# A vision-transformer kernel on one core: the tap chain placed first, inputs in four buffers and in pieces, ternary weights moved from GpSimd to ScalarE and VectorE, new instruction orders

## The chip, the cores and the metric

The kernel runs on one core of a Trainium2 chip. The core has five engines with instruction streams of their own: TensorE (PE in the rows; PEld is its weight load), VectorE (DVE), ScalarE (ACT), GpSimd (POOL) and SyncE (SP, which only starts transfers here). They meet at semaphores. The metric is the time of one execution on the device in microseconds (us), as a median over runs.

## The reference, cut to what matters

128 images of 16 tokens each (2048 tokens, width 256) pass a patch embedding and two layers; each of the four branches is added to `h`:

```python
h = tok(x) + pos_emb                              # 768 -> 256
h = h + attn0(layernorm(h))   # u, v = silu(z @ W_uv); a causal convolution of v along the 16 tokens; (u * o) @ W_o
h = h + ffn0(layernorm(h))    # z @ U1 @ V1 -> gelu -> @ U2 @ V2
h = h + attn1(layernorm(h))   # 16 heads, scores**4 in place of exp
h = h + ffn1(layernorm(h))    # ternary weights, 8-bit activations
```

Two parts of it matter for the change. The 16 taps per channel of the convolution come from a small network on the positions alone:

```python
r = act(idx @ rpe_in_w)
for i in range(3):
    r = act(_layernorm(r, rpe_ln_g[i], rpe_ln_b[i]) @ rpe_hid_w[i])
t = (r @ rpe_out_w) * gamma ** idx
```

And the three weights of the last branch (256x1024 each) are made ternary on the chip:

```python
scale = 1.0 / jnp.clip(jnp.mean(jnp.abs(w)), 1e-05)
wq = jnp.clip(jnp.round(w * scale), -1.0, 1.0) / scale
```

## The kernel before

The tokens are cut in 8 chunks of 256 (two tiles of 128 rows). A word such as `conva.3` is one step of one chunk. Each engine's stream is a list of such words written out by hand (`PE_TEXT`, `ACT_TEXT`, `DVE_TEXT`, `POOL_TEXT`, `SP_TEXT`); a loop per engine emits the instructions of each word, and every step waits on semaphores for its inputs. Engines work strictly in the order of their list. A number behind a word of `PE_TEXT` names the PSUM bank it writes; `bank_free` waits until that bank's last reader is done.

The steps that the change and the prediction touch:

- Input: `xload.c` (L332, SP) brings chunk c (768 KB) into one of two buffers `xT`. The load of chunk c waits for the patch product of chunk c-2. The weights' transfers stand at fixed places behind `xload.1` and `xload.2` (L335 to L341). ScalarE's queue starts five small transfers (L417 to L419), and `rpe_landed` counts three of them together.
- Patch embedding: `patch.c` and `patchb.c` (L608, PE) are the two halves of chunk c's product, 6 matmuls each (2 records for each f32 matmul in the trace). `embed.c` (L784, L788, L791, DVE) adds the positions and takes the statistics; `rs0.c` (L374, L377, POOL) makes the reciprocal deviation, `z0.c` (L799, DVE) normalises, `turn0.c` (L618, PE) transposes, `v.c` and `u.c` (L568, PE) multiply, and `vs.c`, `us.c` (L423, ACT) apply silu.
- Tap chain: `tap0` (L806), then three rounds of `tstat` (L833, L835, DVE), `tvar` (L364, L367, POOL), `tnorm` (L839 to L843, DVE), `tturn` (L584, PE), `tcopy` (L846, DVE), `tmm` (L590, PE) and `tact` (L435, ACT), and at the end `tturn3`, `tcopy3`, `tmm3` (L593, PE) and `ttaps` (L849, L852, DVE). `tgamma` (L817 to L829, DVE) makes the powers of gamma.
- Convolution: `conva` to `convd` (L885, L888, DVE), four lags each, 32 instructions for a chunk in all, which read `v` and `o` in SBUF; `gateo.c` (L893) multiplies by u; `wo.c` (L560, PE) and `addwo.c` (DVE) follow.
- Ternary weights: `wabs0` to `wabs2` (L441, ACT) sum absolute values, `wsum` (L600, PE) multiplies a tile of ones with the sums, `wmean` (L856, L859, DVE) makes mean and reciprocal, and `tern0` to `tern2` (L389, L391, L393, POOL) run three instructions of 128x2048 each for every weight. The raw weights lie in `q_blocks` and `att_blocks` until then.
- First feed-forward: `u1`, `ffa`, `ffb`, `u2`, `v2` on PE, `low`, `hida`, `hidb` (L467) on ACT, and `addv2.c` on DVE. Behind each `hida` and `hidb` ScalarE waits for its own four instructions and frees the banks by hand.

## Time and profile before

| | |
|---|---|
| median of 3 runs | 379.17 us (378.07 to 381.15) |
| the profiled execution | 383.94 us, of which the span in the trace is 382.1 us |
| mean granted TensorE clock in it | 0.951 |
| PE busy | 324.3 us (85%) |
| DVE busy | 298.9 us (78%) |
| ACT busy | 188.0 us (49%) |
| POOL busy | 127.5 us (33%) |

No engine is busy throughout, so the busy shares alone don't say what bounds the kernel: the span has to be read in stretches. A granted clock of 1.00 is 2.4 GHz and 0.50 is 1.2 GHz. A row of the timeline gives start, duration, engine, line, operation and count of what ran in one piece; what stands in brackets is the engine's idle time before it and what ended that.

### The profile page before, as it was taken

The page shows a single profiled execution, that of the slowest core. Times are in us where ns is not written, and L with a number is a line of the kernel's source. Part 1 is how long each engine was busy: PE and PEld are TensorE (multiplying, and loading weights), DVE is VectorE, ACT ScalarE, POOL GpSimd, SP SyncE. Part 2 cuts the span into 40 slices and gives each one's busy share as a digit, 9 for nine tenths or more (in the row PEclk, how much of TensorE's full clock was granted, in tenths as well). Part 3 has the DMA queues.
Part 4 walks back from the last instruction along what each step waited for, and adds up shares of the span by engine and source line. Part 5 has one row for each costly group of instructions (what it writes and reads, how often), then busy time and mean ns, then how long its engine had stood idle before and what let it go on. Part 6 is the DMA issues. An engine that isn't in the chain of part 4 may idle for free. (4 is left out here: it accounts for less than half of the span.)

```text
span 382.1 us, 7705 instructions
## 1 busy us (share of the span) xinstructions
PE 324.3 (85%) x2832; PEld 253.3 (66%) x2832; DVE 298.9 (78%) x815; ACT 188.0 (49%) x327; POOL 127.5 (33%) x174
## 2 busy tenths in 40 slices
PE   1986999829798999999998987769979899988746
...
DVE  0353299999999936856788998997995897987893
...
GB/s 307 209 377 311 82 1 166 0 0 1 2 1 2 3 0 3 0 4 0 2 3 29 0 2 28 2 1 29 2 3 0 2 1 30 3 2 29 27 1 57
DMA packets 4885, 16.43 MB, mean 43 GB/s; under 512 B 448, under 2 KB 2672, under 8 KB 4464
## 3 DMA queue, kind: packets, MB, share of 16 engines
...
q10 hardware_dynamic: 512, 0.80, 0.6%
q8 instruction: 23, 0.38, 0.4%
...
## 5 line engine op out<-in xcount | busy, mean ns | idle before, releaser
L888 DVE SCALAR_TENSOR_TENSOR o<-v,taps,o 128x64 f32<-128x64 f32 (+14 forms) x240 | 85.1, 426 | 0.0
L608 PE MATMUL banks<-wp_sb,xT 128*128 128x256 f32 x192 | 51.9, 432 | 12.2 <-DMA xT<-in_x 12.2
L608 PEld LDWEIGHTS banks<-wp_sb,xT 128*128 128x128 f32 x192 | 41.3, 220 | 19.4 <-issue 12.8
L374 POOL TENSOR_SCALAR ve<-mv 128x2 f32<-128x2 f32 x32 | 8.4, 262 | 134.1 <-DVE mv L791 133.8
L401 POOL TENSOR_SCALAR q_blocks<-qT,by_part_sb 128x512 f32<-128x512 f32 x32 | 24.4, 778 | 39.3 <-ACT qT L492 39.3
L799 DVE TENSOR_SCALAR z<-h,mv,rstd 128x256 f32<-128x256 f32 x64 | 28.4, 488 | 8.0 <-POOL rstd L377 7.8
L568 PE MATMUL banks<-zT,attn_sb 128*128 128x256 f32 x128 | 30.9, 387 | 0.8 <-issue 0.8
L423 ACT ACTIVATE zT<-banks 128x512 f32<-128x512 f32 x24 | 14.0, 594 | 34.7 <-PE banks L618 33.1
L568 PE MATMUL banks<-zT,mixer_sb 128*128 128x256 f32 x128 | 30.1, 383 | 0.8 <-issue 0.8
L410 POOL TENSOR_SCALAR att_blocks<-att,by_part_sb 128x512 f32<-128x512 f32 x32 | 23.1, 741 | 15.7 <-issue 10.0
L540 ACT ACTIVATE gated<-banks,qs 128x512 f32<-128x512 f32 x32 | 21.8, 684 | 12.3 <-PE banks L744 12.2
L383 POOL TENSOR_TENSOR h<-h,by_row_sb 128x512 f32<-128x512 f32 x16 | 23.3, 1454 | 11.6 <-DVE z L799 11.6
L568 PEld LDWEIGHTS banks<-zT,attn_sb 128*128 128x128 f32 x128 | 23.3, 190 | 5.6 <-issue 2.9
L618 PE MATMUL banks<-by_part_sb,z 128*128 128x128 f32 x96 | 16.1, 292 | 12.9 <-DVE z L799 12.9
L467 ACT ACTIVATE hid<-banks,by_part_sb 128x256 f32<-128x256 f32 x64 | 25.0, 476 | 3.3 <-PE banks L643 3.1
L568 PEld LDWEIGHTS banks<-zT,mixer_sb 128*128 128x128 f32 x128 | 23.8, 190 | 4.2 <-issue 1.0
L788 DVE BATCH_NORM_STATS2 stats<-h 128x6 f32<-128x256 f32 x64 | 24.1, 418 | 1.1
L784 DVE TENSOR_TENSOR h<-banks,h 128x512 f32<-128x512 f32 x24 | 16.4, 684 | 10.1 <-PE banks L560 9.9
L377 POOL TENSOR_TENSOR rstd<-ve,half_pow 128x2 f32<-128x2 f32 x32 | 23.2, 724 | 2.7
L975 DVE TENSOR_TENSOR gated<-gated,banks 128x512 f32<-128x512 f32 x32 | 20.8, 677 | 3.3 <-ACT gated L540 3.3
L618 PEld LDWEIGHTS banks<-by_part_sb,z 128*128 128x128 f32 x96 | 11.7, 149 | 17.4 <-DVE z L799 15.9
L655 PE MATMUL banks<-hid,lowrank_sb 128*64 128x256 f32 x128 | 18.4, 408 | 4.8 <-ACTq L471 2.6
(147 smaller groups left out, 689.1 us busy)
## 6 DMA issues: line engine op xcount, KB each, us to landing
...
```

What stands on the lines that cost most here:

```text
L377: pool.tensor_tensor(rstd[g][:, :], ve[g][:, :], half_pow[:, :], ALU.pow).then_inc(rstd_ready[n], 1)
L383: pool.tensor_tensor(h[g][:, :, :], h[g][:, :, :], bias[:, None, :].to_broadcast([P, TT, HID]), ALU.add).then_inc(biased[n], 1)
L401: ins = pool.tensor_scalar(q_blocks[:, :, g, :], qT[b][:, :, :], image_sb[:, g:g + 1], 1.0, ALU.mult, ALU.mult)
L410: ins = pool.tensor_scalar(att_blocks[:, :, g, :], att[b][:, :, :], image_sb[:, g:g + 1], 1.0, ALU.mult, ALU.mult)
L467: act.activation(hid[:, f, :].rearrange("p (t s) -> p t s", t=TT), banks.both(src, c)[:, :, n * P:(n + 1) * P], ACT.Gelu_apprx_tanh, bias= ...
L540: act.activation(gated[b][:, t, n * HALF:(n + 1) * HALF], banks.at(GATE[i], c, 0), ACT.Silu, scale=qs[b][:, 2, t:t + 1]).then_inc(banks.ou ...
L568: ins = pe.matmul(banks.at(op, c)[:, n * CHUNK:(n + 1) * CHUNK], weights[:, ct, first + n * P:first + (n + 1) * P], src[:, ct, :], start=( ...
L608: ins = pe.matmul(banks.at("patch", c)[:, t * HID:(t + 1) * HID], xT[c % XT_BUFS][:, k, tok(t)], wp_sb[:, k, :], start=(k == 0), stop=(k = ...
L618: ins = pe.transpose(banks.at(op, c)[:, ct * CHUNK + t * P:ct * CHUNK + (t + 1) * P], z[n][c % Z_BUFS[n]][:, t, ct * P:(ct + 1) * P], id_s ...
L788: link(vec.bn_stats(stats[g][:, t, :], h[g][:, t, :]))
L799: return [vec.tensor_scalar(slot[:, t, :], h[g][:, t, :], mv[g][:, t, 0:1], rstd[g][:, t:t + 1], ALU.subtract, ALU.mult) for t in range(TT)]
L888: link(vec.scalar_tensor_tensor(dst[:, :, lag:], src[:, :, 0:SEQ - lag], tap, dst[:, :, lag:], ALU.mult, ALU.add))
```

## The change

1. **Inputs.** Four `xT` buffers in place of two; the third and fourth share storage with `gated`. Chunk 0 and the patch weights come in three pieces each (256 KB a piece), and PE waits for each pair of pieces. The other transfers are words of `SP_TEXT`; the two `by_row` transfers move from ScalarE's queue to SP's. `rpe_landed` and `mlp_landed`, and the landing of the raw weights, are split, so that each step waits for what it reads.
2. **Tap chain.** In all lists its steps move forward; `tap0` and the first round no longer wait for `by_part`. `tsilu` stands ahead of `tdecay`.
3. **Products of ones.** Seven 128x128 matmuls of a tile of ones stand first on PE; the tile is now the first thing that POOL writes.
4. **Ternary weights.** `tern0` to `tern2` leave POOL. For each weight ScalarE scales and adds the rounding constant (`ta`), DVE clips (`tb`), and ScalarE subtracts the constant and casts (`tern`). `wabs` writes its unused output to `att_blocks` and waits for the gate and up weights only (the third for the down weights).
5. **Banks.** ScalarE no longer waits for itself and frees banks after `hida`/`hidb`; PE waits on `hid_ready` instead.
6. **New orders** in all five lists, and new bank numbers.

The diff, cut to its core (of the lists only the starts):

```diff
-H_BUFS, XT_BUFS = 5, 2
+H_BUFS, XT_BUFS = 5, 4
 ACT_TEXT = """
-    tdecay.0 tsilu.0 tact0.0 zt0.0 zt0.1 tact1.0 vs.0 tact2.0 wabs0.0 us.0 wabs1.0 vs.1 wabs2.0 zt0.2 zt0.3 us.1
+    tsilu.0 tdecay.0 tact0.0 zt0.0 wabs0.0 tact1.0 wabs1.0 vs.0 wabs2.0 us.0 zt0.1 ta0.0 tact2.0 ta1.0 us.1
+    ta2.0 zt0.2 vs.1 tern0.0 tern1.0 vs.2 us.2 tern2.0 zt1.0 low.0 zt0.3 zt1.1 hida.0 low.1 us.3 vs.3 hidb.0
 SP_TEXT = """
-    xload.0 xload.1 xload.2 xload.3 xload.4 xload.5 xload.6 xload.7 store.0 store.1 store.2 store.3 store.4
+    xload.0 lrest.0 lmix.0 lposb.0 xload.1 xload.2 llow.0 lraw.0 ldown.0 xload.3 xload.4 xload.5 lattn.0 xload.6
...
+        xT = [sb(f"xT{i}", [P, PK, CHUNK])[:, :, :] for i in range(2)]
+        xT += [flat2(gated[i][:, :, :])[:, 0:PK * CHUNK].rearrange("p (k t) -> p k t", t=CHUNK) for i in range(2)]
...
+                if op == "xload" and c == 0:
+
+                    for i in range(3):
+                        sp.dma_start(wp_sb[:, 2 * i:2 * i + 2, :], w_patch[:, 2 * i:2 * i + 2, :]).then_inc(first_landed[i], 16)
+                        sp.dma_start(xT[0][:, 2 * i:2 * i + 2, :], x[0, :, 2 * i:2 * i + 2, :]).then_inc(first_landed[i], 16)
...
-                elif op.startswith("tern"):
-                    n = int(op[-1])
-                    w = raw[TERNARY[n]]
-                    pool.wait_ge(tern_mean, 1)
-                    pool.tensor_scalar(w, w, winv[:, n:n + 1], ROUND, ALU.mult, ALU.add).then_inc(tern_step, 1)
-                    pool.wait_ge(tern_step, 2 * n + 1)
-                    pool.tensor_scalar(w, w, ROUND + 1.0, ROUND - 1.0, ALU.min, ALU.max).then_inc(tern_step, 1)
-                    pool.wait_ge(tern_step, 2 * n + 2)
-                    pool.tensor_scalar(tern[TERNARY[n]], w, -ROUND, 1.0, ALU.add, ALU.mult).then_inc(tern_done, 1)
...
+                elif op.startswith("ta"):
+                    n = int(op[-1])
+                    w = raw[TERNARY[n]]
+                    act.wait_ge(tern_mean, 1)
+                    act.activation(w, w, ACT.Copy, bias=ROUND, scale=winv[:, n:n + 1]).then_inc(tern_scaled, 1)
+                elif op.startswith("tern"):
+                    n = int(op[-1])
+                    act.wait_ge(tern_clipped, n + 1)
+                    act.activation(tern[TERNARY[n]], raw[TERNARY[n]], ACT.Copy, bias=-ROUND).then_inc(tern_done, 1)
...
-                    act.wait_ge(hid_ready, FF * c + 4 * (group + 1))
-                    act.sem_inc(banks.out_of(src, c, 0), 1)
-                    act.sem_inc(banks.out_of(src, c, 1), 1)
...
+            pe.wait_ge(cleared, 1)
+            for _ in range(7):
+                pe.matmul(banks.at("patch", 0)[:, 0:P], ones[:, :], ones[:, :], start=True, stop=True)
...
+                elif op.startswith("tb"):
+                    n = int(op[-1])
+                    w = raw[TERNARY[n]]
+                    vec.wait_ge(tern_scaled, n + 1)
+                    vec.tensor_scalar(w, w, ROUND + 1.0, ROUND - 1.0, ALU.min, ALU.max).then_inc(tern_clipped, 1)
```

PE, the start of its stream, before (three halves of patch products, 18 matmuls, stand ahead of the first transpose of the tap chain, `rz`; the product with `rhT` is `tmm`):

```order
L608 MATMUL banks<-wp_sb,xT 128x256 x18
L584 MATMUL banks<-by_part_sb,rz 32x16
L608 MATMUL banks<-wp_sb,xT 128x256 x6
L590 MATMUL banks<-rpe_w_sb,rhT 16x32
L608 MATMUL banks<-wp_sb,xT 128x256 x6
L618 MATMUL banks<-by_part_sb,z_0 128x128 x4
L584 MATMUL banks<-by_part_sb,rz 32x16
```

The same place of the change:

```order
L597 MATMUL banks<-ones 128x128 x7
L637 MATMUL banks<-wp_sb,xT 128x256 x6
L610 MATMUL banks<-by_part_sb,rz 32x16
L637 MATMUL banks<-wp_sb,xT 128x256 x6
L617 MATMUL banks<-rpe_w_sb,rhT 16x32
L637 MATMUL banks<-wp_sb,xT 128x256 x6
L637 MATMUL banks<-wp_sb,gated 128x256 x6
L647 MATMUL banks<-by_part_sb,z_0 128x128 x4
L610 MATMUL banks<-by_part_sb,rz 32x16
```

One half of chunk 0 is now ahead of the first transpose and one behind it, and no more than one further half stands ahead of the first `tmm`.

POOL, behind the statistics of chunk 3, before (`ve` and `rstd` are one `rs` step; the 128x2048 rows are `tern0` and `tern1`):

```order
L374 TENSOR_SCALAR ve<-mv 128x2
L377 TENSOR_TENSOR rstd<-ve,half_pow 128x2
L389 TENSOR_SCALAR q_blocks<-q_blocks,winv 128x2048
L391 TENSOR_SCALAR q_blocks<-q_blocks 128x2048
L393 TENSOR_SCALAR wg_q<-q_blocks 128x2048
L374 TENSOR_SCALAR ve<-mv 128x2
L377 TENSOR_TENSOR rstd<-ve,half_pow 128x2
L389 TENSOR_SCALAR q_blocks<-q_blocks,winv 128x2048
L391 TENSOR_SCALAR q_blocks<-q_blocks 128x2048
L393 TENSOR_SCALAR wu_q<-q_blocks 128x2048
```

DVE, the end of the tap chain and the start of the convolution, in the change:

```order
L814 TENSOR_TENSOR h<-banks,by_row_sb 128x512
L818 BN_STATS stats<-h 128x6 x2
L821 BN_AGGR mv<-stats 128x2 x2
L886 TENSOR_SCALAR wmean<-banks 128x3
L889 RECIPROCAL winv<-wmean 128x3
L876 COPY rhT<-banks 32x16
L829 TENSOR_SCALAR z_0<-h,mv,rstd 128x256 x2
L894 TENSOR_SCALAR q_blocks<-q_blocks 128x2048
L876 COPY rhT<-banks 32x16
L894 TENSOR_SCALAR q_blocks<-q_blocks 128x2048
L879 COPY taps<-banks 128x32
L882 TENSOR_TENSOR taps<-taps,gamma 128x32
```

On POOL nothing takes the place of the 128x2048 rows. On DVE two of the three clips (L894) and the weights' mean stand ahead of the taps; before, `wmean` stood behind seven of the eight convolution steps of chunks 0 and 1.

## Rows read from the trace of the kernel before

**Rows 1.** The page: busy tenths in 40 slices of 9.55 us.

```profile
PE   1986999829798999999998987769979899988746
...
DVE  0353299999999936856788998997995897987893
```

**Rows 2.** Windows of four stretches: length, busy us (instructions) by engine, clock, DMA.

```profile
core 0: us, PE busy (x) PEld busy (x) DVE busy (x) ACT busy (x) POOL busy (x), PEclk, DMA share, GB/s
0.00:49.20 49.20, 36.97 (x151) 29.40 (x152) 15.62 (x65) 10.09 (x17) 11.07 (x29) 0.93 0.64 250
49.20:107.50 58.30, 46.42 (x250) 38.09 (x250) 58.03 (x147) 12.63 (x24) 23.73 (x17) 0.91 0.09 28
107.50:200.00 92.50, 89.52 (x988) 71.08 (x985) 69.48 (x192) 63.14 (x119) 41.44 (x55) 1.00 0.01 2
200.00:382.10 182.10, 151.34 (x1455) 114.72 (x1452) 155.73 (x414) 102.16 (x168) 51.28 (x73) 0.94 0.04 13
```

**Rows 3.** Timeline of all engines: the tap chain, with patch.3 and u.0 in it.

```profile
18.61 0.19 PE L584 MATMUL banks<-by_part_sb,rz 16*32 16x16 f32 x1
...
24.00 0.17 DVE L833 BATCH_NORM_STATS2 rstats<-rh 16x6 f32<-16x32 f32 x1
...
26.41 0.17 PE L584 MATMUL banks<-by_part_sb,rz 16*32 16x16 f32 x1
...
34.89 5.46 PE L608 MATMUL banks<-wp_sb,xT 128*128 128x256 f32 x12 [3.05 <-DMA xT<-in_x]
...
41.10 0.19 PE L584 MATMUL banks<-by_part_sb,rz 16*32 16x16 f32 x1
...
44.16 1.99 PE L568 MATMUL banks<-zT,mixer_sb 128*128 128x256 f32 x8
```

**Rows 4.** Timeline, DVE: embed.3, z0.3, the convolution's start, and addv2.0.

```profile
44.60 0.69 DVE L784 TENSOR_TENSOR h<-banks,by_row_sb 128x512 f32<-128x512 f32 x1 [3.11 <-PE banks L608]
...
46.11 0.25 DVE L791 BATCH_NORM_AGGREGATE mv<-stats 128x2 f32<-128x6 f32 x2
...
47.56 0.73 DVE L799 TENSOR_SCALAR z<-h,mv,rstd 128x256 f32<-128x256 f32 x2 [1.09 <-POOL rstd L377]
...
49.23 0.61 DVE L885 TENSOR_SCALAR o<-v,taps 128x256 f32<-128x256 f32 x2
...
52.47 12.32 DVE L888 SCALAR_TENSOR_TENSOR o<-v,taps,o 128x240 f32<-128x240 f32 x46
...
107.48 0.67 DVE L784 TENSOR_TENSOR h<-banks,h 128x512 f32<-128x512 f32 x1
```

**Rows 5.** Windows: convolution of chunks 0 and 1; three stretches with POOL on ternary weights.

```profile
49.20:64.70 15.50, 15.50 (x75) 13.71 (x74) 15.47 (x57) 3.31 (x5) 0.00 (x0) 1.00 0.28 87
65.10:71.60 6.50, 6.50 (x31) 5.74 (x31) 6.50 (x7) 1.19 (x2) 6.18 (x3) 1.00 0.04 15
77.10:83.70 6.60, 1.81 (x9) 1.25 (x7) 6.60 (x6) 0.00 (x0) 6.33 (x3) 0.87 0.00 0
97.70:103.70 6.00, 4.40 (x36) 3.06 (x34) 6.00 (x4) 4.68 (x11) 5.76 (x3) 1.00 0.00 0
```

**Rows 6.** Timeline, DVE: the convolution pieces that lie in those stretches.

```profile
65.58 6.45 DVE L888 SCALAR_TENSOR_TENSOR o<-v,taps,o 128x64 f32<-128x64 f32 x8
...
76.36 9.59 DVE L888 SCALAR_TENSOR_TENSOR o<-v,taps,o 128x240 f32<-128x240 f32 x14
...
96.43 8.58 DVE L888 SCALAR_TENSOR_TENSOR o<-v,taps,o 128x192 f32<-128x192 f32 x8
```

**Rows 7.** Timeline, DVE: the same pieces of a later chunk.

```profile
219.49 2.27 DVE L888 SCALAR_TENSOR_TENSOR o<-v,taps,o 128x240 f32<-128x240 f32 x6
...
222.33 2.52 DVE L888 SCALAR_TENSOR_TENSOR o<-v,taps,o 128x192 f32<-128x192 f32 x8
...
227.93 1.48 DVE L888 SCALAR_TENSOR_TENSOR o<-v,taps,o 128x64 f32<-128x64 f32 x8
```

**Rows 8.** Windows of the head: its first transfers, and transfers in full flow.

```profile
0.00:3.00 3.00, 0.00 (x0) 0.00 (x0) 0.00 (x0) 0.00 (x0) 2.47 (x11) 1.00 0.38 98
3.00:14.00 11.00, 6.27 (x16) 5.10 (x17) 3.03 (x20) 3.00 (x4) 3.15 (x7) 1.00 1.02 405
```

**Rows 9.** Windows of patch products (L608): from 7.7 us, and at 41.2 us.

```profile
7.70:13.50 5.80, 5.77 (x14) 4.64 (x15) 1.00 1.02 409
...
41.20:44.00 2.80, 2.78 (x12) 2.20 (x12) 1.00 0.00 0
```

**Rows 10.** Groups by line, ACT: busy us, mean ns of one.

```profile
L467 ACT ACT_TABLE_LOAD x5 | 6.4, 1283 | 6.4 <-PE banks L643 6.4
...
L441 ACT ACTIVATE gated<-q_blocks 128x2048 f32<-128x2048 f32 x2 | 3.8, 1892 | 0.0
```

**Rows 11.** Source view, min/median/max ns: L995 works on 128x1024, L980 on 128x2048.

```profile
L995 DVE TENSOR_SCALAR gated<-gated,qs x16: 721/748/1182, 194.3 to 373.8; 128x1024 f32<-128x1024 f32 x16
L980 DVE TENSOR_REDUCE qs<-gated x8: 2276/2283/2287, 190.2 to 369.3; 128x2 f32<-128x2048 f32 x8
```

More of the change, by code:

```diff
@@ L51 @@
 PE_TEXT = """
-    patch.0:0 patch.1:1 patchb.0 tturn0.0:2 patchb.1 tmm0.0 patch.2:3 turn0.0:4 tturn1.0 turn0.1:5 patchb.2
-    tmm1.0 v.0:6 patch.3:7 turn0.2:0 tturn2.0 patchb.3 tmm2.0 u.0:1 tturn3.0 v.1:4 tmm3.0 turn0.3:5 u.1:3
-    patch.4:6 wsum.0:7 patch.5:1 patchb.4 patchb.5 v.2:2 v.3:4 u.2:0 wo.0:5 u.3:3 patch.6:7 wo.1:2 patchb.6
-    turn1.0:0 patch.7:4 u1.0:6 patchb.7 ffa.0:56 ffb.0:23 turn1.1:0 u2.0:5 u1.1:6 wo.2:0 u2b.0 turn0.4:2 v2.0:3
-    ffa.1:56 v.4:2 u.4:0 ffb.1:56 wo.3:3 turn1.2:2 u2.1:0 turn2.0:5 u2b.1 k.0:6 u1.2:2 q.0:5 v2.1:0 vv.0:3
@@ L72 @@
-    t4b.6:7 t4a.7:5 t4b.7:6 db.6 da.7:0 db.7
+    patch.0:0 tturn0.0:1 patchb.0 tmm0.0 patch.1:2 patch.2:3 turn0.0:4 tturn1.0 patchb.1 tmm1.0 v.0:5 u.0:6
+    patchb.2 tturn2.0 turn0.1:7 wsum.0:0 patch.3:4 tmm2.0 u.1:2 tturn3.0 v.1:5 tmm3.0 turn0.2:6 patchb.3 u.2:7
+    v.2:3 patch.4:0 patch.5:2 patchb.4 patchb.5 patch.6:1 wo.0:6 wo.1:5 patchb.6 patch.7:3 turn1.0:7 patchb.7
+    u1.0:4 turn0.3:6 turn1.1:5 ffa.0:67 u1.1:4 u.3:5 v.3:0 ffb.0:67 u2.0:4 wo.2:5 turn0.4:0 u2b.0 ffa.1:67
+    v2.0:0 ffb.1:45 u2.1:6 u.4:7 u2b.1 turn1.2:4 v.4:5 v2.1:0 turn2.0:7 u1.2:6 wo.3:4 k.0:5 ffa.2:67 q.0:0
```

203 lines of the change are left out of this document (111 added, 92 removed).

## The prediction

> **What bounds the kernel now.** The busy shares name no engine, so I read the span in stretches. In the page's slices [rows 1] the digits of DVE are low up to the fifth slice, then 9 in seven slices running, while PE has 7, 8, 2 and 8 in the seventh to tenth. The windows [rows 2] put numbers to it. Up to 49.2 us DVE is busy for 15.6 us only. From 49.2 to 107.5 us it is busy for 58.0 of 58.3 us: here DVE is the bound, and PE has 11.9 us idle. From 107.5 to 200 us PE is busy for 89.5 of 92.5 us and DVE for 69.5: PE is the bound. After 200 us neither is: PE has 30.8 us idle and DVE 26.4. So two questions decide: when can DVE start on the convolution, and what does it spend its 58 us on?
>
> *The start.* It is the end of the tap chain, at 49.23 us [rows 4]. A round of that chain is short: from its statistics to its transpose 2.4 us (24.00 to 26.41 us) [rows 3]. But its transposes run at 18.6, 26.4 and 41.1 us [rows 3], since they stand behind patch products. The third waits for patch.3, which waits 3.05 us for its input and then takes 5.46 us at the low clock.
>
> *The 58 us.* Two chunks of convolution run in 49.23 to 64.79 us [rows 4], 15.5 us with nothing on POOL [rows 5]. Later pieces are far slower. The timeline shows three pieces with 6.45, 9.59 and 8.58 us [rows 6] whose instructions (64 to 16 columns; 240 to 144; 192 to 144) take 1.48, 2.27 + 2.52 = 4.79 and 2.52 us elsewhere [rows 7]. The excess is 4.97 + 4.80 + 6.06 = 15.8 us. Just there POOL runs its nine ternary instructions, 6.18, 6.33 and 5.76 us in the three windows [rows 5]. DVE counts as busy all the while, so no idle column shows this loss. The Trainium skill (SBUF — State Buffer, Who interferes with whom) has a rule: a DVE instruction with two SBUF inputs contends with a GpSimd instruction that reads SBUF, by an exclusive lock. The trace agrees, with those 15.8 us.
>
> **The change part by part.**
>
> *Head.* Transfers bring 405 GB/s in full flow [rows 8], about 0.4 MB each us, and 98 GB/s over the first 3 us, some 0.3 MB (with 0.7 us for landing, my estimate). Counted in the new order of the queue: the three pairs of chunk 0 are there by about 7.5 us, x.1 at 13, x.2 at 15, the gate and up weights (7.3 MB in all by then) at 21, the down weights at 24, x.3 at 26. A half of a patch product takes 2.8 us at the full clock: 12 records in 2.78 us [rows 9]. PE then goes: patch.0 and patchb.0 to about 12 us, patch.1 and patch.2 to 18.6, turn0.0 and the second tap transpose at 19.4, patchb.1 to 22.4, tmm1, v.0 and u.0 (2.0 us each [rows 3]) to 26.6, patchb.2 and the third transpose at 29.5, turn0.1 and wsum to 30.5, patch.3 to 33.3, u.1, the last transpose at 35.5, v.1 to 37.6, tmm3 to 38.3. The taps follow: the convolution starts at 39.0 in place of 49.2 us. ScalarE stands close behind: wabs0 (1.9 us [rows 10]) waits for the gate weights at 21 us and is ahead of tact1, which PE allows at 22.5; tact2 comes behind ta0 at about 33.5, as PE's tmm2 does. **Gain 10.2 us.**
>
> *What DVE still owes.* At the start of the convolution embed.3 and z0.3 were done before and are not now: 1.76 + 0.73 us [rows 4], **loss 2.5 us**. Two of the three clips `tb` lie ahead of the taps where DVE waits anyway; the third is behind them. No row has a clip of 128x2048. Bounds: the quickest 128x1024 TENSOR_SCALAR takes 0.72 us, so at least 1.25 us for twice that; at most 2.28 us, as the reduction of 128x2048 [rows 11]. It is the same kind of instruction as the first, so I take 1.25: **loss 1.3 us** (to 2.3).
>
> *POOL.* Its nine instructions go and what they hold up with them: **gain 15.8 us**. ScalarE takes six instead, 1.9 us each by wabs [rows 10], 11.3 us; it is busy for 12.6 of 58.3 us in that stretch [rows 2], and its steps that convolution needs (v, u of the next chunk) stand among them with slack of a whole chunk of convolution. Taken as 0; if each stood in the path it would be 11.3. Here the same rule of the Trainium skill (SBUF — State Buffer, Who interferes with whom) speaks against the change: a TENSOR_SCALAR of DVE in its 2-port mode locks GpSimd out as well, so the clips could hold up `rs`. Three of them would be 3.8 us by my 1.25, on POOL, which is idle there; the sum would not change.
>
> *PE as the next bound.* Without the losses DVE would come 10.2 + 15.8 - 2.5 - 1.3 = 22.2 us earlier. PE must keep up. From 49.2 to 107.5 us it was busy for 46.4 us [rows 2], of which some 3 us are the low clock of that stretch (mean 0.91), and it has about 1.5 us more to do, as its head did less: 45 us. From 39 us on that reaches 84 us, against 107.5 for addv2.0 [rows 4], so PE alone would allow 23.5. With both engines nearly full they wait for each other. Going through the new order by the same durations, I find DVE waiting twice: 2.6 us ahead of addwo.0 (wo.0 stands behind five halves of patch products) and 2.5 us ahead of conva.3 (v.3 stands behind ffa.0 and u.3, and ScalarE has a table load of 1.28 us [rows 10] on either side). I put the loss at 4.7 us: addv2.0 at about 88 to 91 us. **Net gain 17.5 us.**
>
> *After it.* The work is the same, PE is the bound up to 200 us, and the new lists are another arrangement with as many steps. ScalarE's list changes 17 times between functions of different tables, before 12 times: five loads more, 6.4 us [rows 10] on an engine with 80 us idle behind 200 us [rows 2]. Taken as 0, up to 6.4. The wait that ScalarE loses behind `hida` and `hidb` is worth little either way. The products of ones run while PE waits for its first input. Rows [rows 9] show 14 records in 5.8 us from 7.7 us and 12 in 2.8 us later, both with a granted clock of 1.00 in the row: the early ones ran at half the pace. If the ones end that, it saves up to 2.9 us, but chunk 0 now waits for its pieces and for x.1 anyway: 0.
>
> **Sum.** Span 382.1 - 17.5 = 364.6 us, so the profiled execution 383.9 - 17.5 = 366.4 us. That execution was 4.8 us above the median of the runs; against the median the sum is 379.2 - 17.5 = **361.7 us**.
>
> **The rivals.**
>
> *R1, the middle pays it back.* The 15.8 us at POOL's cost are real, but PE, or ScalarE with its 11.3 us and five loads, takes over as the bound soon, and only the head and a part remain. For it: PE has just 11.9 us idle in the DVE-bound stretch. Against it: the count above gives PE 45 us of work in 49. Least gain by it: 10.2 - 2.5 - 2.3 = 5.4, most 13: 366 to 374 us, middle 369.
>
> *R2, the new order uses the room behind 200 us too.* PE's 30.8 us idle there are the largest reserve. For it: POOL is free, more work of later chunks can be pulled forward. Against it: nothing that the diff shows shortens that part. A quarter of that reserve, 8 us: 353 us.
>
> *R3, no gain.* The transfers land as before in effect and DVE meets as many stalls by POOL's other work (`rs`, `bias`): within 4 us of 379.
>
> *R4, slower.* ScalarE's queue: wabs0 stands ahead of tact1 and waits for the gate weights. If these 7.3 MB came at less than 405 GB/s, the chain would slip by the same time. It decides once it eats 17.5 us, weights at 39 us in place of 21, that is 195 GB/s; each us beyond is one above 379, and at 170 GB/s it is about 384 us. Eleven us of transfers at 405 GB/s [rows 8] speak against it.
>
> **How the numbers follow.** Forecast (gain of 13 to 22 us, 357 to 366) 0.47; R1 0.26; R2 0.19; R3 0.04; R4 0.04. The range, 352 to 371, holds the forecast, most of R1 and R2, and leaves out about 2 in 10. A change of 1% (3.8 us) is about what a measurement of this kernel can tell from none. Faster by over 1%: 0.47 + 0.26 + 0.19 and a part of R3 out, 0.92; within 1% 0.05; slower 0.03.
>
> **What would show it.** The convolution's first row at 39 us (37 to 42); no piece of eight convolution instructions above 3 us before addv2.0; the clip near 1.25 us; addv2.0 at 88 to 91 us; PE busy for over 90% from 40 to 90 us. The forecast is wrong if tact1 comes after 25 us, if PE idles more than 6 us between 40 and 90 us, or if PE and DVE both idle more behind addv2.0 than the 34 and 49 us of before [rows 2].

## The result, and the profile after

| | before | after |
|---|---|---|
| median of 4 runs each | 380.16 us (378.07 to 383.85) | 351.26 us (350.30 to 352.16) |
| ratio, 95% interval | | 0.9256 (0.920 to 0.9313) |
| profiled execution, its span | 383.94 us, 382.1 us | 351.17 us, 349.4 us |
| mean granted clock in it | 0.951 | 0.985 |

Against the 379.17 us of the prediction the gain is 27.9 us in place of 17.5, and 351.26 us lies just below the range's low end of 352. The page's slices, of 8.74 us now, answer to [rows 1]:

```profile
PE   7899999999998999789899989797999999998735
...
DVE  4435899999999747549799999899999859988993
```

From the fifth to the twelfth slice both engines stand at 8 or 9: the 8 and 2 that PE had in the eighth and ninth slices have gone.

I cut the trace at two rows: the first instruction of the convolution, and the row at which the prediction's sum ends. The second needs a correction. [rows 4] and the prediction call the row at 107.48 us of before `addv2.0`, but it is `addwo.2`. Before's list runs `convc.3 addwo.2 convd.3 addv2.0`, and its DVE timeline has the steps in that order, with `addv2.0` at 110.50 us:

```profile
105.57 1.98 DVE L888 SCALAR_TENSOR_TENSOR o<-v,taps,o 128x128 f32<-128x128 f32 x8
107.48 0.67 DVE L784 TENSOR_TENSOR h<-banks,h 128x512 f32<-128x512 f32 x1
...
109.14 1.44 DVE L888 SCALAR_TENSOR_TENSOR o<-v,taps,o 128x64 f32<-128x64 f32 x8
110.50 0.68 DVE L784 TENSOR_TENSOR h<-banks,h 128x512 f32<-128x512 f32 x1
```

In the change's list `addv2.0` stands ahead of `convc.3` and `convd.3`, and its row is at 83.71 us. So 107.48 and 83.71 us are different steps, but DVE has nearly the same amount of work behind each, 605 and 608 instructions. I keep them as the second cut, because the prediction's sum ends there, and give the cut at `addv2.0` beside it where it changes a reading. First the windows of after (length, busy us of PE, PEld, DVE, ACT, POOL, clock, DMA share, GB/s):

```profile
0.00:37.10 37.10, 33.70 (x159) 27.17 (x160) 17.47 (x63) 18.95 (x22) 10.01 (x27) 1.00 0.88 353
37.10:83.70 46.60, 46.04 (x275) 38.42 (x275) 46.06 (x149) 20.39 (x31) 10.65 (x12) 1.00 0.06 18
83.70:349.40 265.70, 237.03 (x2420) 179.63 (x2416) 226.19 (x608) 166.26 (x286) 91.58 (x126) 0.98 0.03 9
```

[rows 2] has the first two of these stretches of before. Its third, cut at `addwo.2` and then at `addv2.0`:

```profile
107.50:382.10 274.60, 240.87 (x2440) 185.80 (x2436) 225.20 (x605) 165.30 (x287) 92.72 (x128) 0.96 0.03 9
110.50:382.10 271.60, 237.87 (x2415) 183.16 (x2413) 222.27 (x592) 163.57 (x283) 91.78 (x126) 0.96 0.03 9
```

So the span of 382.1 us lost 12.1 us ahead of the convolution (49.2 to 37.1), 11.7 us in the middle (58.3 to 46.6) and 8.9 us behind the second cut (274.6 to 265.7). Together that is 32.7 us; 4.8 of them are the distance of before's profiled execution from its median (383.94 against 379.17 us), which leaves the 27.9. With `addv2.0` as the cut in both kernels the middle lost 14.7 us (61.3 to 46.6) and the stretch behind it 5.9 us (271.6 to 265.7), although after has 16 more DVE instructions behind `addv2.0` than before has.

The timeline of after, PE, at its start: the products of ones, the first piece of chunk 0, the wait for chunk 1's input, the last two transposes of the tap chain, which answer to [rows 3], and four halves of patch products that abut.

```profile
0.98 3.36 PE L597 MATMUL banks<-ones 128*128 128x128 f32 x14 [0.98 <-POOL half_pow L374]
4.42 1.13 PE L637 MATMUL banks<-wp_sb,xT 128*128 128x256 f32 x4
...
13.21 2.86 PE L637 MATMUL banks<-wp_sb,xT 128*128 128x256 f32 x12 [1.22 <-DMA xT<-in_x]
...
28.33 0.19 PE L610 MATMUL banks<-by_part_sb,rz 16*32 16x16 f32 x1
...
33.93 0.19 PE L610 MATMUL banks<-by_part_sb,rh 16*32 16x16 f32 x1
...
43.05 10.52 PE L637 MATMUL banks<-wp_sb,xT 128*128 128x256 f32 x48
```

ScalarE in the same timeline, `wabs0` with `tact1` behind it:

```profile
21.11 1.91 ACT L454 ACTIVATE att_blocks<-q_blocks 128x2048 f32<-128x2048 f32 x1 [1.37 <-DMA q_blocks<-in_w_gate_up]
...
23.01 0.17 ACT L448 ACTIVATE rh<-banks 16x32 f32<-16x32 f32 x1
```

And DVE, which answers to [rows 4] and [rows 6]: the start of the convolution, `addwo.0`, `z0.3` (64.74), a piece of eight, and `addv2.0`.

```profile
37.07 0.62 DVE L920 TENSOR_SCALAR o<-v,taps 128x256 f32<-128x256 f32 x2
...
58.12 0.66 DVE L814 TENSOR_TENSOR h<-banks,h 128x512 f32<-128x512 f32 x1
...
64.74 1.69 DVE L829 TENSOR_SCALAR z<-h,mv,rstd 128x256 f32<-128x256 f32 x2
66.35 2.51 DVE L923 SCALAR_TENSOR_TENSOR o<-v,taps,o 128x192 f32<-128x192 f32 x8
...
83.71 0.68 DVE L814 TENSOR_TENSOR h<-banks,h 128x512 f32<-128x512 f32 x1
```

The reader sees no idle time ahead of `addwo.0` or `addv2.0`, and 2.51 us for a piece that took 8.58 in [rows 6].

### The profile page after: what moved, and what is told of

The parts are those of the page before. It is cut to its first block and busy times, and to the rows that moved or that the text cites. A ratio compares the mean times of both kernels' runs of the same rounds, so it can differ in the third digit from the quotient of the medians.

```text
span 349.4 us, 7727 instructions
## 1 busy us (share of the span) xinstructions
PE 316.8 (91%) x2846; PEld 245.2 (70%) x2846; DVE 289.7 (83%) x818; ACT 205.6 (59%) x338; POOL 112.2 (32%) x165
## 5 line engine op out<-in xcount | busy, mean ns | idle before, releaser
L923 DVE SCALAR_TENSOR_TENSOR o<-v,taps,o 128x192 f32<-128x192 f32 (+14 forms) x240 | 71.0, 365 | 0.0
L406 POOL TENSOR_TENSOR h<-h,by_row_sb 128x512 f32<-128x512 f32 x16 | 26.1, 1631 | 22.6 <-DVE z L829 22.6
L424 POOL TENSOR_SCALAR att_blocks<-att,by_part_sb 128x512 f32<-128x512 f32 x32 | 22.5, 721 | 28.7 <-issue 18.5
L589 PE MATMUL banks<-zT,attn_sb 128*128 128x256 f32 x128 | 31.2, 387 | 0.0
L829 DVE TENSOR_SCALAR z<-h,mv,rstd 128x256 f32<-128x256 f32 x64 | 27.1, 464 | 4.7 <-POOL rstd L400 4.1
L589 PE MATMUL banks<-zT,mixer_sb 128*128 128x256 f32 x128 | 30.6, 385 | 0.0
L436 ACT ACTIVATE zT<-banks 128x512 f32<-128x512 f32 x24 | 14.4, 600 | 24.0 <-PE banks L647 23.5
L589 PEld LDWEIGHTS banks<-zT,attn_sb 128*128 128x128 f32 x128 | 23.5, 190 | 4.5 <-issue 0.8
L589 PEld LDWEIGHTS banks<-zT,mixer_sb 128*128 128x128 f32 x128 | 23.6, 190 | 4.1 <-issue 1.1
L436 ACT ACTIVATE gated_qT<-banks 128x1024 bf16<-128x1024 f16 x16 | 16.1, 1024 | 16.8 <-PE banks L784 16.8
L637 PE MATMUL banks<-wp_sb,xT 128*128 128x256 f32 x96 | 22.5, 386 | 2.4 <-DMA xT<-in_x 2.3
L542 ACT ACTIVATE att_blocks<-att,by_part_sb 128x512 f32<-128x512 f32 x32 | 20.5, 718 | 3.3 <-PE banks L748 2.9
L774 PE MATMUL banks<-wg_q,xqT 128*128 128x512 bf16 x64 | 19.5, 386 | 3.1 <-issue 1.6
L637 PE MATMUL banks<-wp_sb,gated 128*128 128x256 f32 x96 | 21.9, 380 | 0.0
```

The lines of the kernel that those rows point to most:

```text
L406: pool.tensor_tensor(h[g][:, :, :], h[g][:, :, :], bias[:, None, :].to_broadcast([P, TT, HID]), ALU.add).then_inc(biased[n], 1)
L436: act.activation(dst, src, func, **how).then_inc(banks.out_of(op, c), 1)
L542: ins = act.activation(att_blocks[:, :, g, :], att[b][:, :, :], ACT.Copy, scale=image_sb[:, g:g + 1])
L589: ins = pe.matmul(banks.at(op, c)[:, n * CHUNK:(n + 1) * CHUNK], weights[:, ct, first + n * P:first + (n + 1) * P], src[:, ct, :], start=( ...
L637: ins = pe.matmul(banks.at("patch", c)[:, t * HID:(t + 1) * HID], xT[c % XT_BUFS][:, k, tok(t)], wp_sb[:, k, :], start=(k == 0), stop=(k = ...
L829: return [vec.tensor_scalar(slot[:, t, :], h[g][:, t, :], mv[g][:, t, 0:1], rstd[g][:, t:t + 1], ALU.subtract, ALU.mult) for t in range(TT)]
```

## The experiments

The change was timed beside a median of 380.2 us for the kernel before, the experiments in four sets beside 380.8 (1 to 4), 381.0 (5, 6, 8, 9), 379.9 (7, 10, 11) and 379.7 us (12). Two kernels of different sets that are 1 us apart are not told apart by their medians; their traces show where each stands.

**1. Ternary weights off POOL, in the kernel before.** The words `ta`, `tb` and `tern` of the change in the old lists, nothing else.

```diff
-    vs.2 us.2 vs.3 us.3 zt1.0
+    vs.2 us.2 ta0.0 ta1.0 vs.3 us.3 ta2.0 tern0.0 tern1.0 tern2.0 zt1.0
...
-    posb.0 tvar0.0 rs0.0 rs0.1 tvar1.0 rs0.2 tvar2.0 rs0.3 tern0.0 rs1.0 tern1.0 rs1.1 bias0.0 rs0.4 bias0.1
-    tern2.0 rs1.2
+    posb.0 tvar0.0 rs0.0 rs0.1 tvar1.0 rs0.2 tvar2.0 rs0.3 rs1.0 rs1.1 bias0.0 rs0.4 bias0.1
+    rs1.2
```

> The kernel before with one part of the change only: the ternary weights move from GpSimd to ScalarE (six instructions, behind us.2 and vs.3) and DVE (three clips); all other orders and the inputs stay. Theory A (GpSimd's nine instructions hold up DVE, which is the bound from 49 us on): the three pieces of convolution fall from 6.45, 9.59 and 8.58 us to about 1.5, 4.8 and 2.5 us (15.8 us), the clips cost 3.7 us, so addv2.0 starts about 12 us earlier (95 us in place of 107.5) and the time falls by 9 to 12 us, to 368 to 371 us. Theory B (PE takes over at once, since it has 11.9 us idle there and much is in its queue): the pieces get shorter, but the time falls by less than 4 us.

Measured: 371.86 us, ratio 0.9806 (0.9728 to 0.9885). DVE's timeline:

```profile
65.72 1.47 DVE L894 SCALAR_TENSOR_TENSOR o<-v,taps,o 128x64 f32<-128x64 f32 x8
69.57 1.23 DVE L865 TENSOR_SCALAR q_blocks<-q_blocks 128x2048 f32<-128x2048 f32 x1 [2.38 <-ACT q_blocks L439]
...
79.57 2.52 DVE L894 SCALAR_TENSOR_TENSOR o<-v,taps,o 128x192 f32<-128x192 f32 x8
...
100.06 0.69 DVE L785 TENSOR_TENSOR h<-banks,h 128x512 f32<-128x512 f32 x1 [1.41 <-PE banks L561]
```

The piece that took 6.45 us [rows 6] takes 1.47, the clean rate of [rows 7]. The last row is `addwo.2` (`addv2.0` follows at 103.10 us). Both come 7.4 us earlier than in before, where theory A had about 12: 15.8 less three clips (3.7), a wait of 2.38 us for ScalarE's first scaled weight and 1.41 for PE is 8.3, and 0.9 us are not accounted for. The time fell by 9.0 us beside the 380.8 of its set, the low end of A's 9 to 12. The term of POOL stands, and what it costs elsewhere is seen.

**2. The old orders with all the new code.** The change with the lists and banks of before, into which only the words of the ternary steps are put as in experiment 1.

```diff
 PE_TEXT, ACT_TEXT, DVE_TEXT, POOL_TEXT   (of the change)
-    the new orders and bank numbers
+    the orders and bank numbers of experiment 1
```

> The changed kernel's code (four input buffers and pieces, products of ones, ternary weights on ScalarE and VectorE, banks freed by hid_ready, the new transfer list), but with the orders and bank numbers of the kernel before on PE, ScalarE, VectorE and GpSimd (the ternary steps put in behind us.2 and vs.3, and in the convolution). So the tap chain stays where it was in PE's list. Theory A (the new orders give the gain that I did not forecast, both in the head and behind addv2.0): 362 to 367 us, with the convolution starting near 43 us and 272 to 276 us from addv2.0 to the end, as before. Theory B (the gain behind addv2.0 comes from the code: banks, waits, ScalarE): 352 to 357 us, with 264 to 268 us from addv2.0 to the end.

Measured: 369.15 us, ratio 0.9726 (0.9645 to 0.9807). Both theories missed the time: the code alone brings 11.7 us and the new orders, on top of it, 17.9. Theory A's 272 to 276 us behind the cut came true (272.1), its start at 43 us did not (45.54). The windows, cut at the convolution's start and at `addwo.2` (94.89 us); the last one is cut at `addv2.0` (97.93 us):

```profile
0.00:45.50 45.50, 37.47 (x165) 29.87 (x166) 16.98 (x65) 10.09 (x17) 11.05 (x29) 0.92 0.77 305
45.50:94.90 49.40, 42.63 (x230) 35.47 (x230) 46.67 (x151) 22.52 (x29) 5.45 (x8) 0.97 0.00 1
94.90:367.00 272.10, 237.76 (x2444) 183.86 (x2456) 224.56 (x604) 165.43 (x289) 93.02 (x128) 0.98 0.03 9
97.90:367.00 269.10, 234.76 (x2425) 181.90 (x2434) 221.63 (x592) 164.44 (x287) 92.08 (x126) 0.98 0.03 9
```

The new orders take 8.4 us from the first stretch (45.5 to 37.1), 2.8 from the middle (49.4 to 46.6) and 6.4 from the last (272.1 to 265.7). Cut at `addv2.0` they take 5.8 from the middle (52.4 to 46.6) and 3.4 from the last (269.1 to 265.7). In the last stretch PE is busy for 237.8 (by the later cut 234.8) and 237.0 us, so its work is nearly the same. Its idle time falls from 34.3 us, by either cut, to 28.7 us.

**3. Ternary weights back on POOL, in the changed kernel.** `ta` and `tb` go, `tern0` to `tern2` stand on POOL behind `rs0.2`, with the three instructions of before.

```diff
-    tvar0.0 posb.0 rs0.0 tvar1.0 rs0.1 tvar2.0 rs0.2 rs0.3
+    tvar0.0 posb.0 rs0.0 tvar1.0 rs0.1 tvar2.0 rs0.2 tern0.0 tern1.0 tern2.0 rs0.3
```

> The changed kernel with the ternary weights back on GpSimd, all nine instructions behind rs0.2, where GpSimd has nothing else to do until 58 us; the six steps of ScalarE and the three clips of VectorE are gone. Theory A (port): GpSimd runs from 30.5 to about 50 us, of which some 13 us beside the convolution of chunks 0 and 1; DVE's pieces there grow by 10 to 12 us, less 1.2 us for the clip that it no longer does, and the time is 9 to 11 us longer, 360 to 362 us. Theory B (PE is the bound in that stretch of the changed kernel, being busy for 49.4 of 50 us, and DVE has slack): at most 4 us longer, 355 us.

Measured: 363.12 us, 11.9 more than the change. DVE's timeline at the start of the convolution:

```profile
37.24 4.00 DVE L914 TENSOR_SCALAR o<-v,taps 128x256 f32<-128x256 f32 x2
41.16 8.95 DVE L917 SCALAR_TENSOR_TENSOR o<-v,taps,o 128x240 f32<-128x240 f32 x6
```

The convolution starts as early as in the change, and its first eight instructions take 12.8 us in place of 2.7. The stretch behind `addv2.0` (95.53 us) is 265.7 us again. Theory A holds, a little above its 9 to 11 us.

**4. The disputed cost by itself: POOL reads.** The changed kernel with a memset and nine more instructions on POOL, which read and write `hid`; it is not in use yet, and only `hida.0` waits for them.

```diff
+                elif op == "extra":
+                    pool.wait_ge(tern_mean, 1)
+                    spare = flat2(hid[:, :, :])
+                    pool.memset(spare, 0.5).then_inc(extra_step, 1)
+                    for i in range(9):
+                        pool.wait_ge(extra_step, i + 1)
+                        pool.tensor_scalar(spare, spare, 1.0, 0.5, ALU.min, ALU.max).then_inc(extra_step, 1)
```

> The changed kernel with nothing taken away: GpSimd gets nine further instructions of 128x2048 that read and write a tile which is unused until hida.0, behind rs0.2, and one memset ahead of them. Nothing waits for them but hida.0 at 72 us. Theory A (port): the convolution of chunks 0 and 1 takes 10 to 13 us longer than 15.7 us though it needs nothing from GpSimd. Theory B (DVE was slow for another reason, such as PE's or ScalarE's traffic): it stays within 1 us.

Measured: 367.03 us in a single run, 15.8 more than the change, for instructions whose result nothing uses. Timeline, POOL and DVE:

```profile
33.37 19.70 POOL L415 TENSOR_SCALAR hid<-hid 128x2048 f32<-128x2048 f32 x9
```

```profile
41.20 4.02 DVE L930 TENSOR_SCALAR o<-v,taps 128x256 f32<-128x256 f32 x2
45.15 8.87 DVE L933 SCALAR_TENSOR_TENSOR o<-v,taps,o 128x240 f32<-128x240 f32 x6
```

The first eight instructions take 10.0 us longer than in the change. The convolution also starts 4.1 us later: ahead of it `z0.2` takes 3.77 us in place of 0.86, and the second clip 2.83 in place of 1.23. DVE takes nothing from these POOL instructions and doesn't wait for them, so the cost is contention, not a dependence.

**5. The same with writes only.** Nine memsets of 128x2048 in place of the reading instructions.

```diff
+                    for i in range(9):
+                        pool.memset(spare, 0.5).then_inc(extra_step, 1)
+                        pool.wait_ge(extra_step, i + 1)
```

> The changed kernel with nine more instructions on POOL, behind the statistics of chunk 2, each a memset of 128x2048 into storage that is not in use yet; they write and read nothing, only hida.0 waits for them, and the output is unchanged. The kernel with nine reading instructions of that shape at that place took 15.8 us more than the changed kernel and had pieces of 4.02 us (2 convolution instructions) and 8.87 us (6). Theory A (only reads on POOL's side hold DVE up, as the rule that the prediction cites says): convolution pieces beside the memsets at the clean rate (2 in about 0.7 us, 6 in about 2.3), 350 to 353 us. Theory B (any long POOL instruction holds DVE up): pieces as with the reads, about 1.5 to 2 us each instruction, and 5 to 15 us more, 356 to 366 us.

Measured: 361.48 us in a single run, 10.2 more than the change. POOL and DVE:

```profile
31.60 18.76 POOL L413 MEMSET hid<- 128x2048 f32 x9
```

```profile
41.44 3.42 DVE L929 TENSOR_SCALAR o<-v,taps 128x256 f32<-128x256 f32 x2
44.78 2.25 DVE L932 SCALAR_TENSOR_TENSOR o<-v,taps,o 128x240 f32<-128x240 f32 x6
46.96 3.55 DVE L929 TENSOR_SCALAR o<-v,taps 128x256 f32<-128x256 f32 x2
```

Each theory was half right. The instruction with two SBUF inputs runs at its clean rate beside memsets (six in 2.25 us), and the one with a single input does not: two take 3.4 to 3.6 us in place of 0.62. Both clips were held up too (2.90 and 2.82 us for 1.23), and `z0.2` (3.68). A kind of instruction that I had left out of the expectation carries the 10 us: the rule that it names speaks of instructions with two SBUF inputs, and theory A stretched it over `tensor_scalar`.

The Trainium skill (SBUF — State Buffer, Who interferes with whom) has both halves: an instruction of DVE with two SBUF inputs meets only a GpSimd instruction that reads, and a `tensor_scalar` in its 2-port mode meets any. The traces of experiments 4 and 5 agree, with 8.87 us against 2.25 for six of the first kind, and about 4.0 against 3.4 us for two of the second. POOL is held up in its turn. In experiment 5 the two memsets that ran into the clips took 2.76 and 2.77 us, where the others took 1.8. In experiment 4 the first clip ran at its clean rate (1.21 us), and the POOL instruction that started with it took 2.95 us in place of 1.9.

**6. ScalarE's waits behind `hida` and `hidb` put back (part 5 undone).**

```diff
+                    act.wait_ge(hid_ready, FF * c + 4 * (group + 1))
+                    act.sem_inc(banks.out_of(src, c, 0), 1)
+                    act.sem_inc(banks.out_of(src, c, 1), 1)
...
-                    if last and last[0] in ("ffa", "ffb"):
-                        pe.wait_ge(hid_ready, FF * last[1] + (4 if last[0] == "ffa" else 8))
```

> The changed kernel with its part 5 undone alone: behind each hida and hidb ScalarE again waits for its own four instructions and frees the two banks by hand, and PE waits for the banks by count. Orders, buffers and everything else stay. With the old orders the code parts together left the stretch behind addv2.0 2.5 us shorter (274.6 to 272.1 us), and nothing tells yet which of them. Theory A (the prediction's term, 'worth little either way'): the same time within 1.5 us, 350 to 353 us. Theory B (the waits are worth the 2.5 us and more, since ScalarE's next step starts sooner in 14 places behind addv2.0): 353.5 to 357 us, with ScalarE's idle time behind hida and hidb put down to itself.

Measured: 352.46 us, ratio to before 0.926 (0.9215 to 0.9306) where the change has 0.9256. That lies in theory A's range and is not told apart from nothing.

**7. Part 5 alone, in the kernel before.** The same edit the other way round.

```diff
-                    act.wait_ge(hid_ready, FF * c + 4 * (group + 1))
-                    act.sem_inc(banks.out_of(src, c, 0), 1)
-                    act.sem_inc(banks.out_of(src, c, 1), 1)
```

> The kernel before with part 5 of the change alone: ScalarE no longer waits for its own four instructions behind hida and hidb, and PE waits on their count instead. The changed kernel with these waits put back took 352.46 in place of 351.26 us. Theory A (the waits are worth about as much in the old orders): 1 to 2.5 us below the kernel before, 378.5 to 380, and that is part of the 2.5 us by which the stretch behind addv2.0 was shorter with the new code in the old orders. Theory B (in the old orders with their 34 us of PE idle time the waits lie off the path): within 1 us of the kernel before.

Measured: 379.66 us over 10 runs, beside 379.93 over 17 of before, ratio 0.9975 (0.9931 to 1.0019). Theory B. Its stretch behind `addwo.2` (106.53 to 378.1 us) is 271.6 us, that behind `addv2.0` (109.56 us) 268.5 us.

**8. No products of ones.**

```diff
-            pe.wait_ge(cleared, 1)
-            for _ in range(7):
-                pe.matmul(banks.at("patch", 0)[:, 0:P], ones[:, :], ones[:, :], start=True, stop=True)
```

> The changed kernel without the seven products of ones at the start of PE. Theory A (the ones end the early half pace of the first patch products): patch.0 and patchb.0 run 6 records at half the pace, about 2.5 to 3 us later; the convolution starts 0 to 3 us later than 37.1 us, 351 to 354 us, and less than 1 us of it where PE waits for pieces anyway. Theory B (the half pace ends by itself or lies in waits for the transfers): no row differs by more than 0.5 us, 350.5 to 352 us.

Measured: 352.54 us, ratio 0.9262 (0.921 to 0.9314). PE:

```profile
4.43 2.07 PE L634 MATMUL banks<-wp_sb,xT 128*128 128x256 f32 x4 [4.43 <-DMA xT<-in_x]
6.82 3.58 PE L634 MATMUL banks<-wp_sb,xT 128*128 128x256 f32 x8 [0.32 <-DMA xT<-in_x]
...
13.57 2.86 PE L634 MATMUL banks<-wp_sb,xT 128*128 128x256 f32 x12
```

The ones do end a half pace, in most executions: 12 records take 5.65 us without them, and four take 1.13 us with them (in experiment 6, which has the ones too, the first four still took 2.07 us). But `patchb.0`, later by 1.5 us, only uses up the 1.22 us that PE waited for chunk 1's input, and the convolution starts at 37.44 in place of 37.07 us. The product of chunk 1 shows it: 13.57 against 13.21 us. The prediction's 0 was near enough, for its reason.

**9. Two input buffers.**

```diff
-H_BUFS, XT_BUFS = 5, 4
+H_BUFS, XT_BUFS = 5, 2
```

> The changed kernel with two input buffers in place of four, all else as it is: the load of chunk 2 waits for patchb.0 and that of chunk 3 for patchb.1, and the transfers queued behind them wait too. Theory A (four buffers carry a good part of the earlier start): in the changed order the weights stand behind chunk 2's input, so wabs0, wsum and tact1 come later; patchb.0 ends at 11.8 us, about when the queue reaches chunk 2, so this costs 0 to 1 us, and chunk 3's load waits for patchb.1 at 22 us, still ahead of patch.3 at about 30: 351 to 353 us. Theory B (the buffers matter): the queue stands still for several us, the gate and up weights come 3 us later or more, the convolution starts at 40 us or later, 354 to 358 us.

Measured: 355.29 us, ratio 0.934 (0.9282 to 0.9397). PE, then DVE:

```profile
56.32 2.83 PE L637 MATMUL banks<-wp_sb,xT 128*128 128x256 f32 x12 [2.12 <-DMA xT<-in_x]
```

```profile
60.92 0.69 DVE L814 TENSOR_TENSOR h<-banks,h 128x512 f32<-128x512 f32 x1 [2.08 <-PE banks L581]
```

The time is theory B's, but the cost is not in the head, where either theory had put it (start at 37.70 us). It is in the middle: `patch.6` waits for a load that itself waits for chunk 4's product, `wo.0` stands behind `patch.6`, and `addwo.0` waits 2.08 us. The middle takes 2.3 us more (48.9), the start comes 0.6 us later and the last stretch takes 1.0 more: four buffers are worth some 4 us, mostly because PE is full in the middle. This is also the wait of 2.6 us that the prediction had expected ahead of `addwo.0`: PE makes that date with nothing to spare, and misses it as soon as it loses 2 us.

**10 to 12. Small changes of order in the head,** to see whether what the start gains is kept. First `tact1` ahead of `wabs0` and `tact2` ahead of `ta0`:

```diff
-    tsilu.0 tdecay.0 tact0.0 zt0.0 wabs0.0 tact1.0 wabs1.0 vs.0 wabs2.0 us.0 zt0.1 ta0.0 tact2.0 ta1.0 us.1
+    tsilu.0 tdecay.0 tact0.0 zt0.0 tact1.0 wabs0.0 wabs1.0 vs.0 wabs2.0 us.0 zt0.1 tact2.0 ta0.0 ta1.0 us.1
```

> The changed kernel with two pairs of words swapped in ScalarE's list: tact1 ahead of wabs0 and tact2 ahead of ta0. In the changed kernel's trace wabs0 waits for the gate and up weights to 21.11 us and holds tact1 up to 23.01 us, although its product (tmm1) ends at 22.16 us. Theory A (the tap chain still sets the convolution's start): tact1 at 22.2 us, but its statistics and transpose are in time anyway for a PE stream whose third transpose stands at 28.3 us behind products, so only what waits behind tmm2 moves: convolution start 0 to 0.8 us earlier, 350 to 351.5 us. Theory B (the prediction's rival of ScalarE's queue: tact1 behind wabs0 is on the path in full): 0.9 us earlier, and wsum, wmean and the clips no later, 350 us or below.

Then also the mixer weights behind chunk 2's input:

```diff
-    xload.0 lrest.0 lmix.0 lposb.0 xload.1 xload.2 llow.0
+    xload.0 lrest.0 lposb.0 xload.1 xload.2 lmix.0 llow.0
```

> As the kernel with tact1 and tact2 first, and SyncE starts the mixer weights (768 KB) behind the input of chunk 2 in place of ahead of the position rows and of chunk 1's input. They are first read at 22.1 us. In the changed kernel's trace PE waits 1.22 us for chunk 1's input and DVE's embed.0 waits 2.22 us for the position rows. 768 KB are 1.9 us at the 405 GB/s that the trace of before shows, so both come up to 1.9 us earlier. Theory A (transfers still set PE's pace in the head): PE's 1.22 us wait goes, the chain and the convolution's start come 1.2 to 2 us earlier than 37.1 us, 348.5 to 350 us. Theory B (PE then waits for chunk 2 or the chain's other steps instead, or the tail gives it back): the start moves but the time stays within 1 us of 351.3.

And the same with `tact2` behind `ta0` again:

> The changed kernel with tact1 ahead of wabs0 and with the mixer weights behind chunk 2's input, but tact2 behind ta0 as in the changed kernel. With tact2 ahead of ta0 the first clip waited 1.9 us more for ScalarE and the copy tcopy3, which stands behind that clip on DVE, came late: the convolution started at 36.58 us although PE ran 1.2 us ahead of the changed kernel. Both kernels then took 46.6 to 46.7 us up to addv2.0 and 265.7 us behind it. Theory A (what the start gains is kept in full): start at 35.7 to 36.1 us, addv2.0 at 82.4 to 82.8, span 348.0 to 348.5 and time 349.8 to 350.6 us. Theory B (the middle, in which PE and DVE are both full, gives it back): start as in A, but addv2.0 at 83.3 or later and 351 us or more.

Measured: 352.13 us (0.9254, 0.9206 to 0.9302), 352.09 us (0.9255, 0.9207 to 0.9304) and 350.82 us (0.9224, 0.9172 to 0.9275). DVE in the first of them:

```profile
34.28 1.23 DVE L894 TENSOR_SCALAR q_blocks<-q_blocks 128x2048 f32<-128x2048 f32 x1 [1.90 <-ACT q_blocks L460]
35.42 0.15 DVE L876 COPY rhT<-banks 32x16 f32<-32x16 f32 x1
...
37.76 0.62 DVE L920 TENSOR_SCALAR o<-v,taps 128x256 f32<-128x256 f32 x2
```

In the last of them:

```profile
35.91 0.61 DVE L920 TENSOR_SCALAR o<-v,taps 128x256 f32<-128x256 f32 x2
...
82.60 0.69 DVE L814 TENSOR_TENSOR h<-banks,h 128x512 f32<-128x512 f32 x1
```

Both theories of the first missed: `ta0`, later by one short step, made the clip late, and `tcopy3`, queued behind the clip on DVE, waited with it. It started the convolution 0.7 us later, not earlier. With the mixer weights late PE no longer waits for chunk 1, and the start comes at 36.58 and 35.91 us. From there to `addv2.0` the three kernels and the change take 46.6 to 46.7 us each; what the start gains is kept. Behind it they took 265.7, 265.7 and 266.6 us. So the second kernel followed its theory B (the start moves, the time does not), and the third its theory A up to `addv2.0`, with 0.2 us more in the time than A allowed. The last kernel is the fastest median of all, but its 0.4 us below the change's is less than these sets can tell apart.

## Why the prediction was wrong in its size

**Head: 10.2 us forecast, 12.1 measured.** The mechanism held: the convolution starts at 37.07 us, at the edge of the 37 to 42 that the text named. `wabs0` ran at 21.11 us, where the queue's count had 21. The step that was mis-sized is PE's count of durations, built from pieces that stand apart. Halves that abut are shorter each: in after's PE timeline the four at 43.05 us took 10.52 us, 2.63 each, where the count had 2.8, and 16 records of L589 took 3.62 us, where it had 2.0 for eight. The 0.7 us for landing had no row behind it; the third pair of pieces was there at 7.80 us, against 7.5 in the count.

**What DVE owes, POOL, the clips: right as a sum.** 15.8 less 2.5 and 1.3 is 12.0 us less work for DVE in the middle; its busy time fell from 58.03 to 46.06 us, by 11.97. That the two agree so closely is partly luck, since the two middles end at different steps: `convc.3` (1.98 us) and `wmean` (0.3 us) are in before's alone, `addwo.2` with its statistics (1.7 us) in after's alone, and these nearly cancel. Inside the sum `z0.3` took 1.69 us where [rows 4] had 0.73, beside an addition of 128x512 on POOL that itself took 3.29 us for a usual 1.28. The clip came out near the 1.25 us that the sum used, but the text's lower bound was not one: twice 0.72 us is 1.44, and what was taken off is not said. Source view of after, min, median and max ns:

```profile
L894 DVE TENSOR_SCALAR q_blocks<-q_blocks x2: 1227/1228/1228, 32.6 to 34.6; 128x2048 f32<-128x2048 f32 x2
```

ScalarE's six instructions cost nothing on the path, as said; experiment 1 shows 2.38 us of them where they are placed less well. That a clip also holds POOL up, as weighed there, is seen in experiments 4 and 5. In the change it costs nothing: POOL is idle from 31.4 to 58.3 us, and all three clips (32.59, 34.56 and 55.32 us) lie in that time.

**"I put the loss at 4.7 us": this step failed.** Neither wait came. `addwo.0` ran at 58.12 us without idle time ahead of it, and the middle lost 0.5 us in all to idle DVE. `addv2.0` came at 83.71 us, not at 88 to 91; of the 6.3 us against the sum's 90.0, 1.9 are from the head and 4.4 from here. The 90.0 were counted from 107.5 us, the row of `addwo.2`; from the true `addv2.0` they would have been 93.0. The text's two waits are 5.1 us together, and why it took 4.7 it doesn't say. Both were differences of two long sums, so PE's overcounted durations went straight into them: from the end of `tmm3` to that of `wo.0` the count's durations give some 23.5 us (my estimate from them), and PE took 21.4 us (36.5 to 57.9 us). That is 2 of the 2.6 us of the first wait; for the second, ahead of `conva.3` (76.90 us, no idle time), the runs don't show what was wrong in the count. Experiment 9 shows how near they were.

**"After it ... Taken as 0": this step failed most.** It measured 8.9 us from the row where the sum ended, and 5.9 us from `addv2.0`. The length of this stretch sorts twelve experiments and the two kernels by their orders alone. Old orders, behind `addwo.2` and in brackets behind `addv2.0`: 274.6 us (271.6) for before, 272.6 (269.6) for experiment 1, 272.1 (269.1) for 2 and 271.6 (268.5) for 7. New orders, behind `addv2.0`: 265.7 (after), 265.7 (3), 266.9 (4), 265.0 (5), 267.2 (6), 266.8 (8), 266.7 (9), 265.7, 265.7 and 266.6 (10 to 12), whether the stretch began at 82.6 or at 98.3 us. The 1 us between the shorter and the longer of these goes with the clock: the mean granted clock of the stretch is 0.98 where it took 265.0 to 265.7 us and 0.97 where it took 266.6 to 267.2. So the code parts do nothing there that can be seen (experiments 6 and 7 say so for the banks). The new orders take 6.4 us by the prediction's row and 3.4 by `addv2.0` (experiment 2 against after), and the rest, some 2.5 us, is the profiled execution of before: its clock was 0.951, and those of experiments 1, 2 and 7 were 0.963 to 0.971. The term that the prediction set to zero is thus at least 3.4 us.

What the orders do there is to take away waits of PE, 5.6 us by either cut. The waits of PE by line in that stretch, old orders with new code (us in total, times, longest):

```profile
PE banks L783 <- DVE gated L1029: 5.7, 3, 4.1
PE banks L747 <- ACT att_blocks L541: 3.3, 3, 1.4
PE banks L684 <- ACT hid L488: 3.2, 2, 2.2
```

After (its L784, L748 and L685 are the same products):

```profile
PE banks L784 <- DVE gated L1030: 5.3, 4, 4.1
PE banks L735 <- DVE s_abs L979: 3.6, 3, 2.3
...
PE banks L748 <- ACT att_blocks L542: 1.5, 1, 1.5
```

The wait for `hid` is gone and that for `att_blocks` halved; the one at the end of the program, 4.1 us, stays. A new one of 3.6 us takes back a part. No single wait holds the 5.6 us. Which swaps in the lists do it wasn't tried: the lists depend on each other, and no half of them was run in the old order.

The five more table loads came as counted: 17 in after, 12 in before, 1283 ns each. What they cost isn't measured by themselves; the stretch became shorter with them in it.

**Readings that were off.** In [rows 1] PE has 9, 8, 2 and 9 in the seventh to tenth slices, and DVE has 9 in nine slices running; [rows 4] has 56 of the 64 instructions of two chunks in 49.23 to 64.79 us. None of these enters the sum. The row at 107.48 us does, and its mistake cancels only because the work behind it is nearly that behind `addv2.0` of the change.

**The rivals.** R2 (the new order uses the room behind; 353 us) had the right mechanism and the right place; it deserved more than 0.19. In the last 182.1 us of the span, what lies behind 200 us in before, PE is idle for 30.8 us in before, 32.6 in experiment 2 and 22.7 in after. The last two differ by 9.9 us, of which 4.3 are lost again between the cut and there (1.7 us idle in experiment 2, 6.0 in after). Its 8 us were more than the 3.4 to 6.4 us that the orders gained in this stretch. Against it stood that "nothing that the diff shows shortens that part". That argued from instructions, but the room was in waits, which a diff of lists does not show. R1 asked whether PE takes over as the bound. It does become full (49.4 of 50 us busy from 40 to 90 us), but the 45 us of work that the text counted fit the 46.6 us. R3 fell with DVE's busy time. R4's condition, late weights, was absent.

**The base.** Subtracting from the median was right. The span fell by 32.7 us, but 4.8 of it was the profiled execution's distance from the median. All executions of the kernel before bear it out: they scatter between 377.9 and 384.0 us, those above 383 have a mean clock of 0.951 to 0.955 and those below 379.5 one of 0.964 to 0.973.
